# Expert weights fetched as two transfers, the down part on its filled rows only

### What does this kernel compute?

```python
a = jax.nn.silu(g) * u * cw.T[:, :, None]      # layer 0, experts
return jnp.einsum('eti,eih->th', a, Wd)
...
for e in range(N_EXPERTS):                     # layer 1, experts
    w_e = jnp.sum(jnp.where(topk_idx == e, topk_weight, 0.0), axis=-1)
    y = y + w_e[:, None] * _glu_ffn(x, gate_up_weights[e], down_weights[e])
```

### What was edited?

The load of a tile's weights becomes two transfers on the same queue and the same semaphore: the gate and up columns on all 128 rows, and the down columns on 112 rows (layer 0) or 88 rows (layer 1). TensorE waits for both.

```diff
-                    sp.dma_start(wg[g % NW][:, 0:W_ROW[layer]], moe_w[layer][bass.ds(row, P), :]).then_inc(w_in[g % NW], 16)
+                    up, dn = 2 * DC * HID[layer], HALF[layer]
+                    sp.dma_start(wg[g % NW][:, 0:up], moe_w[layer][bass.ds(row, P), 0:up]).then_inc(w_in[g % NW], 16)
+                    sp.dma_start(wg[g % NW][0:dn, up:W_ROW[layer]], moe_w[layer][bass.ds(row, dn), up:W_ROW[layer]]).then_inc(w_in[g % NW], 16)
...
-                    pe.wait_ge(w_in[g % NW], 16 * (g // NW + 1))
+                    pe.wait_ge(w_in[g % NW], 32 * (g // NW + 1))
```

### Where does the old version spend its time?

The page is one execution under the profiler, slowest core; times in us unless marked ns, Lnnn a source line. Parts: engine busy times, 40 slices in busy tenths (PEclk is TensorE's granted clock), DMA queues, the critical chain, the costliest instruction groups (busy, mean ns, idle before and its releaser), DMA issues.

```text
span 1482.4 us, 22956 instructions
## 1 busy us (share of the span) xinstructions
PE 1281.6 (86%) x7292; PEld 1026.5 (69%) x7292; DVE 904.5 (61%) x2569; ACT 632.5 (43%) x1609; POOL 610.1 (41%) x586
## 2 busy tenths in 40 slices
PE   4798867099998997499999899999997789999995
PEld 4687666056565654398999899888896566666674
DVE  5557754345454543578778888788787444444446
ACT  5434511034343333265655565655554223333330
POOL 0421734666675764400031103422313427776743
PEclk9899988599999999699999999999999799999998
DMA  4100101579998996400000000100101139999966
GB/s 126 47 1 1 60 27 59 210 275 363 349 359 324 351 348 217 125 1 1 1 29 12 29 2 29 61 12 19 42 11 38 67 139 316 327 331 331 319 215 228
DMA packets 75238, 215.08 MB, mean 145 GB/s; under 512 B 13936, under 2 KB 35056, under 8 KB 75120
## 3 DMA queue, kind: packets, MB, share of 16 engines
q1 hardware_dynamic: 50160, 147.25, 28.1%
q0 software_dynamic: 22848, 64.28, 13.0%
q10 hardware_dynamic: 2112, 2.10, 0.4%
HBM read 170.97 MB, written 42.60 MB: 144 GB/s over the span
## 4 chain that ended last, share of the span: by engine, by line
PE 55%; DVE 15%; POOL 10%; issue 8%; DMA 7%; ACT 5%; POOLq 0%; SPq 0%; DVEq 0%; ACTq 0%
PE ps L465 30%; PE ps L1541 10%; PE ps L1564 6%; DMA xg<-xs,xix 6%; POOL xs L595 3%; PE ps L1627 3%; POOL ys L613 3%; POOL xg L607 2%; DVE cacc L987 2%; PE ps L1530 2%; PE ps L1553 2%; DVE xt L1029 1%; ACT pr L860 1%; DVE bst L1018 1%; DVE smx L1275 1%
## 5 line engine op out<-in xcount | busy, mean ns | idle before, releaser
L1541 PE MATMUL ps<-wg,xts 128*128 128x448 f32 (+1 forms) x696 | 296.3, 508 | 0.3 <-issue 0.3
L607 POOL DMA_INDIRECT xg<-xs,xix x174 | 168.0, 965 | 63.2 <-issue 50.9
L1564 PE MATMUL ps<-wg,ats 112*128 112x256 f32 (+1 forms) x696 | 190.5, 396 | 1.9 <-DVE ats L1215 1.0
L1564 PEld LDWEIGHTS ps<-wg,ats 112*128 112x128 f32 (+1 forms) x696 | 118.0, 189 | 96.9 <-DVE ats L1215 87.7
L570 POOL TENSOR_TENSOR rstd<-vin,half_c 128x4 f32<-128x4 f32 x16 | 16.4, 1022 | 377.2 <-DVE vin L1023 377.2
L595 POOL DMA_INDIRECT xs<-xt,slots x128 | 130.0, 1016 | 95.2 <-DVE slots L1114 57.9
L1215 DVE COPY ats<-ps 112x256 f32<-112x256 f32 (+1 forms) x174 | 73.5, 422 | 142.3 <-PE ps L1553 142.3
L613 POOL DMA_INDIRECT ys<-pl,yix x116 | 117.7, 1015 | 78.8 <-DVE yix L1229 41.8
L806 ACT ACTIVATE sg<-ps 128x224 f32<-128x224 f32 (+1 forms) x174 | 59.0, 339 | 183.6 <-PE ps L1541 183.6
L860 ACT ACTIVATE pr<-ps,smx 128x256 f32<-128x256 f32 x256 | 117.4, 477 | 1.9 <-DVE smx L1277 1.7
L1541 PEld LDWEIGHTS ps<-wg,xts 128*128 128x128 f32 x696 | 106.1, 192 | 1.6 <-issue 1.3
(11 more groups left out here) (257 smaller groups left out, 3594.9 us busy)
## 6 DMA issues: line engine op xcount, KB each, us to landing
wg<-in_moe SPq DMA_DIRECT2D x95, 704.0 KB, 6.1
wg<-in_moe SPq DMA_DIRECT2D x79, 608.0 KB, 5.6
pl<-ys SPq DMA_DIRECT2D x18, 512.0 KB, 3.9
wg<-ys SPq DMA_DIRECT2D x14, 512.0 KB, 8.1
pl<-in_w_att SPq DMA_DIRECT2D x10, 512.0 KB, 8.2
mraw<-in_w_mix SPq DMA_DIRECT2D x7, 512.0 KB, 4.1
xg<-xs,xix POOLq DMA_INDIRECT x174, 5.2
xt<-in_x SPq DMA_DIRECT2D x4, 512.0 KB, 5.8
```

The source lines that it names most:

```text
L607: pool.indirect_dma_start(xg[g % NX][:].bitcast(U32), None, xs, bass.IndirectOffsetOnAxis(ap=xix[:, j:j + 1], axis=0)).then_inc(xg_in[g % ...
L1541: mm = nc.tensor.matmul(ps[:, 2 + g % 2, 0:n], xts[g % 2][:, c], wg[g % NW][:, c * n:(c + 1) * n], start=c == 0, stop=c == DC - 1, skip_gr ...
L1564: mm = nc.tensor.matmul(ps[:, 6 + g % 2, 0:D], ats[g % 2][0:n, k], wg[g % NW][0:n, o + k * D:o + (k + 1) * D], start=k == 0, stop=k == 1, ...
```

### How fast was the old version?

| | before |
|---|---|
| median of 3 runs | 1484.92 us (1481.24 to 1486.73) |
| profiled execution, its own time | 1484.43 us |
| span of the profile | 1482.4 us |
| mean granted clock of TensorE | 0.941 |
| TensorE matmul busy | 1281.6 us (86%) |
| ScalarE / VectorE / GpSimd busy | 632.5 / 904.5 / 610.1 us |
| moved by DMA | 215.08 MB in 75238 packets |

### What was expected?

The prediction took TensorE to bound the expert stages, with DMA engines as full, so only waits could go: 6 us, 1 us and 1 us, sum 8 us off 1484.9, so 1477 us, likeliest between 1467 and 1489.

### Faster or slower?

New time over old: 1.0217, so slower.

| | before | after |
|---|---|---|
| median | 1483.66 us (1481.24 to 1486.73, 4 runs) | 1514.59 us (1506.14 to 1522.91, 4 runs) |
| ratio, 95% interval | | 1.0217 (1.0188 to 1.0247) |
| profiled execution, its own time | 1484.43 us | 1506.14 us |
| span | 1482.4 us | 1504.3 us |
| expert stage of layer 0, first gate/up matmul to last down matmul | 299.7 to 585.8: 286.1 us | 302.1 to 606.8: 304.7 us |

The change makes the kernel 2.2% slower, 31 us by the medians. The profiled execution is the fastest of the four, so its trace shows 22 us of them. Of these 18.6 us lie inside the expert stage of layer 0, 4.4 us inside that of layer 1, and 2.4 us ahead of the first gate and up matmul; the work between the two stages was a little shorter.

The account below looks back on a forecast made before the run.

Parts of the forecast that it names:

- What bounds the stages: In both expert stages: TensorE at its limit, DMA engines as full (share 0.98 and 0.97); TensorE waits for gathered tokens.
- the price of the bytes left out: Expert weight loads: 32 KB and 80 KB less save 0.09 and 0.25 us of DMA time per tile.
- 8 us of gain: Shorter waits: roughly 6 us of 18.8 us, 1 us in the second expert stage, 1 us at the two openings.
- no matmul waits for its expert's weights: In the expert stages weights are asked for six tiles ahead, so no matmul waits for them; no size given.
- The way to the other side: Expert loads: rows dealt unevenly to 16 engines, fullest saves nothing, plus second transfer's cost; 17 us lost, 1502 us; chance 0.20 slower.
- The assumed 0.1 us per tile: Work added to a full DMA engine in each of 174 tiles, if TensorE has to wait for it: 17 us lost.
- The second transfer: On the SyncE queue: 174 more issues of about 0.34 us each, off the path, as the queue has time.
- shorter rows: On the DMA engines: shorter rows replace long ones, so a gathered row waits less behind them; no separate size.

### Why was the prediction wrong?

The kernel was forecast at 1477 us and took 1514.6.

The main cause of the measured outcome: loading the down weights on 112 or 88 of the 128 partitions makes the packets slower, its own and those of other transfers, and tokens and other weights then come too late for engines that had little to spare. Scatter packets of 4096 bytes, which the change doesn't touch, took 201 ns instead of 159, and the rate in layer 0 fell from 358 to 314 GB/s, where leaving out the same bytes on all 128 rows gave 345. With the down transfer on all 128 rows and all else of the change kept, the kernel took 1477.9 us instead of 1514.6, a little less than before (1482.1 beside it).

- **What bounds the stages was right in part.** The prediction called TensorE and the DMA engines both full (48.99 of 50 us busy, DMA share 0.98) and named the gathered tokens as what TensorE waits for. TensorE was at its limit. The DMA share doesn't show the same of the DMA engines: in layer 1 it was 0.97 at 327 GB/s before, and 0.97 at 302 GB/s where bytes were left out on all 128 rows and TensorE was busy all 50 us. The waits for tokens in layer 0 did take part of the loss: 6.4 us ahead of matmuls became 11.8, and 12.4 us ahead of weight loads became 23.2.
- **The step that failed is the price of the bytes left out.** The prediction took 32 KB and 80 KB off each load, priced them at the 358 and 327 GB/s that the engines moved before, and expected 8 us of gain from shorter waits. The rate didn't stay: it fell with the way the rows were asked for. At 314 GB/s one tile's share of the traffic, 672 KB of weights and some 262 KB of gathered and scattered rows, takes 3.0 us by estimate, longer than TensorE's 2.84 us for a tile (402.89 to 405.73 us of the kernel before). The expert stage of layer 0 grew from 286.1 to 304.7 us in the profiled execution.
- **That no matmul waits for its expert's weights held after the change too, but a second path was missing.** TensorE sat idle 0.3 us in all ahead of the gate and up matmuls before and 6.5 us after, and the long ones of these waits each follow a late copy of the transposed tokens by ScalarE. ScalarE was held up by a load of attention weights that shares the DMA engines: it waited 0 us for such loads before, 15.3 us after, and 53.1 us with the 64-row halves. In layer 0 TensorE's idle time after the change grew by 5.4 us at the tokens, by 6.2 us at the gate and up matmuls and by 4.4 us ahead of the down matmuls, 16 of the 18.6 us. No run took ScalarE's wait away, so how much of the loss it carries by itself is read from these waits and not shown.
- **The way to the other side was named, for the wrong reason.** It spoke of rows dealt unevenly, with the fullest engine saving nothing. But all 16 engines finish a 112-row transfer, as the count of completion packets shows, which is 7 rows each if they share evenly, and the 112-row transfers cost most: with the change in layer 0 alone the kernel took 1509.4 us. The uneven case is the 88 rows of layer 1, which 11 engines finish. With two full transfers in layer 0 and 88 down rows in layer 1 the kernel took 1484.9 us against 1477.9 with full transfers in both, a cost of 6 to 7 us. The assumed 0.1 us per tile was too small for layer 0: 18.6 us over 95 tiles are 0.20 us, and 0.26 us where the change stood in layer 0 alone (311.1 against 286.1 us). That the 1502 us of this rival lie nearer to the measured 1514.6 is no merit of its reason.
- **The second transfer was rightly taken as free, and shorter rows as a help.** Two transfers of 128 rows each were 0.3% faster than one (ratio 0.997, 0.9955 to 0.9985), with the waits ahead of matmuls for tokens in layer 0 down from 6.4 to 3.5 us. The prediction gave no share of its 8 us to this apart from the bytes.
- **The bytes themselves are worth little.** Left out as columns of all 128 rows, so that the row set stays whole (and part of the down weights is missing from the computation), they gave 1475.6 us against 1477.9, with intervals that overlap. TensorE was already busy 49 to 50 of 50 us.

What stands behind the slowdown was narrowed by two more runs. Loading 112 whole rows and then the rest took 1546.0 us, so short rows are not to blame. Loading all rows whole, but as 64 and 64, took 1561.6 us: there the bytes are those of before, 16 engines finish each half (the queue of the weight loads had 51680 packets, 95 x 16 completion packets more than the 50160 before), and the row packets are as many and as long, yet one takes 385 ns instead of 215. So the cause is which rows, and with them which partitions, one transfer covers. Likeliest is that it changes which engine writes which partitions. The Trainium skill describes a structure that would do this: by "SBUF — State Buffer", section "Door 1: The DMA port swizzle", groups of 4 partitions belong to one of 16 ports, and by "DMA: Bandwidth & Descriptors", section "The descriptor swizzle", a 128-row transfer gives each engine the 8 partitions of one port. A transfer of 112, 88 or 64 rows could then send engines to each other's ports. That reading agrees with which of the six runs were slow, but the profiles do not record engine and partition of a packet, so it is an explanation and not shown. For the halves there is a simpler one that no run tells from it: one transfer reaches only half of the partitions, whoever carries it. That the source side in HBM plays a part, by the order in which its rows are read, wasn't tried either.

### What carries over to other kernels?

A DMA share near 1 doesn't show that the DMA engines are at their limit, and a rate that falls beside it can be bytes that are no longer there: 327 GB/s became 302 with no loss where columns were left out. What shows slower transfers is the packets of a queue that was not touched (159 ns to 201 here). When transfers get slower, look at every engine that waits for one, also for a side job: here ScalarE waited for attention weights, and the expert matmuls waited for ScalarE. In a kernel like this one, don't trim the rows of a frequent load below the full 128 partitions to save padding; trim columns, or leave the zeros. Here a long row could be split by columns at no cost (1477.9 against 1482.1 us), but not by partitions (1561.6 us).

### What did the runs show of the hardware that was not expected?

- Two transfers of 64 rows instead of one of 128, with the same bytes and row length, cut the rate in layer 0 from 358 to 257 GB/s (350 to 400 us) at a DMA share of 1.03.
- The slowdown reaches other queues: scatter packets of GpSimd took 221 ns instead of 159 beside those halves.
- It ends with the transfers that cause it: where only layer 0 had 112 whole rows, 64-row halves or the change, the expert stage of layer 1, loaded with 128 rows in the same execution, took 213.5, 214.4 and 214.4 us, as before the change (214.6).
- The share of the DMA engines stayed at 0.97 while the rate went from 327 to 302 GB/s, with TensorE busy 49.81 and 50.00 of 50 us (1300 to 1350 us, before the change and with columns left out).
- A 2048-byte packet took 84 ns and a 3584-byte packet 140 ns, together 224 ns against 215 ns for one of 5632 bytes: splitting a row added 4% to its packets, and the kernel was still no slower.
